# Adjacency stage: a static slot blended from two edge blocks, an extra pass only where both are needed, and TensorE products of constants ahead of the edges

**Trace summary.** How to read it: one execution, slowest core, us unless ns; L and a number is a source line. 1 busy time by engine, 2 the same in 40 slices (tenths; PEclk the granted TensorE clock), 3 DMA queues, 4 the chain that set the end, 5 groups by cost and what they waited for, 6 DMA issues and landing times.

```text
span 2203.3 us, 30580 instructions
## 1 busy us (share of the span) xinstructions
PE 2134.1 (97%) x10662; PEld 1874.0 (85%) x10662; DVE 1544.1 (70%) x2664; ACT 1083.6 (49%) x2032; POOL 592.1 (27%) x1036
## 2 busy tenths in 40 slices
PE   8999985899999999999999999999999999999999
PEld 8999964597688888888888888888888888888888
DVE  8964575464876677777777776677777777776665
ACT  6952352453644454445554544454445555544453
POOL 4500001111133322223332233322223332233320
PEclk9999985999999999999999999999999999999999
DMA  2002022510111111111111111111111111111111
GB/s 66 2 10 68 1 87 84 160 33 30 34 48 39 44 39 39 39 62 39 39 39 44 48 48 44 39 39 39 46 56 39 39 44 39 48 53 39 39 39 57
DMA packets 71022, 101.35 MB, mean 46 GB/s; under 512 B 5847, under 2 KB 41255, under 8 KB 70871
## 3 DMA queue, kind: packets, MB, share of 16 engines
q1 hardware_dynamic: 67523, 93.70, 13.6%
q0 software_dynamic: 3040, 5.19, 0.8%
q10 hardware_dynamic: 308, 0.51, 0.1%
HBM read 91.63 MB, written 7.74 MB: 45 GB/s over the span
## 4 chain that ended last, share of the span: by engine, by line
PE 76%; DVE 0%; issue 0%; ACT 0%
PE psum L690 25%; PE psum L691 25%; PE psum L692 25%; PE psum L2345 1%; PE psum L2236 0%; PE psum L2226 0%; ACT w_forms_hi L2077 0%; ACT f_rows L684 0%; DVE x_rows L2525 0%; DVE stats L653 0%; PE psum L2243 0%; DVE norm_shift L646 0%; DVE x_rows L2492 0%; DVE hidden L2409 0%; ACT w_forms_hi L2075 0%
## 5 line engine op out<-in xcount | busy, mean ns | idle before, releaser
L690 PE MATMUL psum<-w_hi,hidden_hi 128*125 128x512 f32 x1280 | 503.9, 394 | 2.4 <-issue 2.4
L692 PE MATMUL psum<-w_hi,hidden_lo 128*125 128x512 f32 x1280 | 505.2, 395 | 0.0
L691 PE MATMUL psum<-w_lo,hidden_hi 128*125 128x512 f32 x1280 | 505.0, 395 | 0.0
L691 PE MATMUL psum<-x_forms_lo,w_forms_hi 128*128 128x418 f32 x1260 | 445.4, 353 | 0.0
L2492 DVE SCALAR_TENSOR_TENSOR x_rows<-psum,leaf_by_token,x_rows 125x512 f32<-125x512 f32 x320 | 234.0, 748 | 255.2 <-PE psum L692 255.2
L2018 POOL TENSOR_TENSOR w_forms<-w_raw 128x128 f32<-128x128 f32 x189 | 104.8, 583 | 1121.8 <-PE psum L692 579.5
L2116 ACT ACTIVATE hidden<-psum 128x418 f32<-128x418 f32 x315 | 162.0, 514 | 488.1 <-PE psum L692 485.9
L690 PEld LDWEIGHTS psum<-w_hi,hidden_hi 128*125 128x125 f32 x1280 | 237.8, 186 | 58.8 <-issue 2.7
L692 PEld LDWEIGHTS psum<-w_hi,hidden_lo 128*125 128x125 f32 x1280 | 237.1, 185 | 59.1
L691 PEld LDWEIGHTS psum<-w_lo,hidden_hi 128*125 128x125 f32 x1280 | 237.5, 186 | 54.4
L2465 DVE TENSOR_TENSOR hidden_lo<-hidden,hidden_hi 128x418 fp32r<-128x418 f32 (+1 forms) x384 | 255.2, 691 | 21.2 <-ACT hidden_hi L2138 21.2
(11 more groups left out here) (381 smaller groups left out, 3438.8 us busy)
## 6 DMA issues: line engine op xcount, KB each, us to landing
w_raw<-in_w SPq DMA_DIRECT2D x127, 512.0 KB, 3.7
expert_raw<-in_experts SPq DMA_DIRECT2D x8, 1024.0 KB, 5.8
expert_results_d<-expert_results SPq DMA_DIRECT2D x16, 160.0 KB, 4.8
c_rows_d<-c_rows SPq DMA_DIRECT2D x10, 250.0 KB
x_rows<-in_x SPq DMA_DIRECT2D x5, 448.0 KB
W_raw<-in_gnn_W SPq DMA_DIRECT2D x4, 512.0 KB, 4.4
W_raw<-in_gnn_W SPq DMA_DIRECT2D x1, 2048.0 KB, 9.4
b_by_token<-in_b SPq DMA_DIRECT2D x8, 256.0 KB, 3.8
```

The source lines that it names most:

```text
L690: t.matmul(out, stat[0], mov[0], start=start, stop=False, skip_group_check=again)
L691: t.matmul(out, stat[0], mov[1], start=False, stop=False, skip_group_check=again)
L692: return t.matmul(out, stat[1], mov[0], start=False, stop=stop, skip_group_check=again)
```

**Starting point.**

| | kernel before |
|---|---|
| median of 3 runs | 2203.53 us (2201.79 to 2205.0) |
| profiled execution | span 2203.3 us |
| PE busy over the span | 2134.1 us (97%) |
| DVE, ACT, POOL busy over the span | 1544.1, 1083.6, 592.1 us |
| 0 to 10 us of the span: PE, DVE busy | 3.34, 7.05 us |
| 50 to 60 us: PE, DVE, ACT, POOL busy | 10.00, 10.00, 9.32, 6.21 us |
| 110 to 120 us: PE, DVE, ACT, POOL busy | 10.00, 9.86, 9.89, 5.55 us |
| L412 column_onehot, DVE, x30 | 30.7 us, mean 1022 ns |
| L423 column_onehot_more, DVE, x90 | 27.5 us, mean 306 ns |
| L594 low_weighted, ACT, x120 | 38.3 us, mean 401 ns |
| L515 and L522, PE, products of x between sets | 6.0 us x40, 9.9 us x80 |

**Reference program.**

```python
src = randint(0, 1250, (20000,)); dst = randint(0, 1250, (20000,))
order = argsort(dst); src, dst = src[order], dst[order]
# layer 0: agg = segment_sum(x[src], dst)                -> A0[src, dst] += 1
# layer 1: agg = segment_sum(x[src] * weight, dst)       -> A1[src, dst] += weight
```

**Modification.**

- A window now has three picked blocks: first, third, second (PICKS). The first static slot takes, on each partition, the edge of the first block where that edge lies inside the window, and the edge of the third block elsewhere (`blend`); the second slot is the second block.
- The run-time pass of a set (`more`, `more_used_of`) is taken only where some window of the set has a partition on which the edges of the first and of the third block both lie inside, or has more than three blocks. A product of ones with `overlap` counts the former. The pass of set n-1 comes after the static work of set n on all engines, and drains lag by two sets. The buffers of the pass are single instead of double.
- The order of the preparation: keys are picked before low parts; ScalarE instead of VectorE copies `by_block`; VectorE has about a dozen more small operations on 125 x 90 or 125 x 180 elements.
- The closing product of a bank has 2 columns instead of 128.
- `keep_busy`: 40, 4, 10 and 8 products of a 128 x 128 tile of zeros in four places of TensorE's preparation.

```diff
+PICKS = (0, 2, 1)
...
-    c[:, C_COL:C_LOW] = np.arange(COLUMNS)
+    c[:, C_COL:C_LOW] = np.arange(1, COLUMNS + 1)
...
-    c[:, C_W2K:C_SEL] = KEY * np.arange(1, NW + 1)
-    c[:, C_SEL:C_Q] = (2 * p[:, None, None] + np.arange(2)[:, None] - np.arange(SLOTS)).reshape(128, 2 * SLOTS)
+    c[:, C_W2K:C_SEL] = KEY * np.arange(1, NW + 1) - 1
+    c[:, C_SEL:C_Q] = (2 * p[:, None, None] + np.arange(2)[:, None] - np.array(PICKS)).reshape(128, 2 * len(PICKS))
...
+            v.wait_ge(turned, KEY_PICKED)
+            s.then(v.tensor_tensor(place[:, :, :], picked(PICK_KEY, slice(0, 2)),
+                                   g.w2k[0:EB, :].unsqueeze(1).to_broadcast([EB, 2, NW]), ALU.subtract))
+            s.then(v.scalar_tensor_tensor(out=inside[:, :, :], in0=place[:, :, :], scalar=float(COLUMNS + 1),
+                                          in1=place[:, :, :], op0=ALU.is_lt, op1=ALU.mult))
+            s.then(v.scalar_tensor_tensor(out=third_key[:, :], in0=inside[:, 0, :], scalar=0.0,
+                                          in1=inside[:, 1, :], op0=ALU.is_le, op1=ALU.mult))
+            s.mark(v.tensor_tensor(g.pair_key[:, :, 0], inside[:, 0, :], third_key[:, :], ALU.max))
+            at.first_in = s.mark(v.tensor_single_scalar(first_in[:, :], inside[:, 0, :], 0.0, ALU.is_gt))
+            at.keys = s.mark(v.tensor_tensor(g.pair_key[:, :, 1], picked(PICK_KEY)[:, 2, :], g.w2k[0:EB, :],
+                                             ALU.subtract))
+
+            def columns_of(n):
+                windows = slice(n * SET, (n + 1) * SET)
+                shape = [EB, SET_PAIRS, COLUMNS]
+                v.tensor_tensor(E[:, n % RING], g.columns[0:EB, :].unsqueeze(1).to_broadcast(shape),
+                                g.pair_key[:, windows, :].rearrange("p w u -> p (w u)").unsqueeze(2).to_broadcast(shape),
+                                ALU.is_equal).then_inc(column_made, 1)
+
+            def lows_of(n):
+                windows = slice(n * SET, (n + 1) * SET)
+                shape = [EB, SET_PAIRS, 128]
+                v.tensor_tensor(L[:, n % RING], g.lows[0:EB, :].unsqueeze(1).to_broadcast(shape),
+                                g.pair_low[:, windows, :].rearrange("p w u -> p (w u)").unsqueeze(2).to_broadcast(shape),
+                                ALU.is_equal).then_inc(low_made, 1)
+
+            def blend(a, to):
+
+                first, third = two[:, a, 0, :], two[:, a, 1, :]
+                s.mark(v.tensor_tensor(first_part[:, a], first, first_in[:, :], ALU.mult))
+                s.then(v.scalar_tensor_tensor(out=third_part[:, a], in0=first_in[:, :], scalar=0.0, in1=third,
+                                              op0=ALU.is_equal, op1=ALU.mult))
+                return s.mark(v.tensor_tensor(to, first_part[:, a], third_part[:, a], ALU.add))
...
+            def more(n):
+                with v.Fori(0, extra[n % LOAD]):
+                    more_made_of(n, lambda j: late_low[:, n * SET + j:n * SET + j + 1],
+                                 lambda j: late_key[:, n * SET + j:n * SET + j + 1], lambda j: 0.0)
+                    blocks = load_rest(v, rest, n)
+                    lo = load_first(v, first, n)
+                    with v.Fori(0, blocks) as k:
+                        more_made_of(n, lambda j: g.by_block[:, 1, bass.ds(lo[j] + k + len(PICKS), 1)],
+                                     lambda j: g.by_block[:, 0, bass.ds(lo[j] + k + len(PICKS), 1)],
+                                     lambda j: float(KEY * (n * SET + j + 1) - 1))
+
+            s.wait(at.keys)
+            columns_of(0)
+            v.wait_ge(pair_copied, LOW_COPIED)
+            at.lows = blend(0, g.pair_low[:, :, 0])
+            s.wait(at.lows)
+            lows_of(0)
+            v.wait_ge(pair_copied, WEIGHT_COPIED)
+            at.weights = blend(1, g.pair_w[:, :, 0])
+            at.overlap = s.mark(v.scalar_tensor_tensor(out=overlap[:, :], in0=inside[:, 1, :], scalar=0.0,
+                                                       in1=first_in[:, :], op0=ALU.is_gt, op1=ALU.mult))
+            s.mark(v.tensor_tensor(late_low[:, :], two[:, 0, 1, :], first_in[:, :], ALU.mult))
+            at.late = s.mark(v.tensor_copy(late_key[:, :], place[:, 1, :]))
             for n in range(NSETS):
-                pairs = pairs_of(n)
-                windows = slice(n * SET, n * SET + pairs // SLOTS)
-                if n == 0:
...
-                v.reg_mov(need, m)
-                with v.Fori(0, extra[n % LOAD]) as k:
-                    lo = load_first(v, first, n)
-                    v.wait_ge(more_used, v.snap(need))
-                    for j in range(pairs // SLOTS):
-                        b = lo[j] + k
-                        v.tensor_scalar(L_more[:, n % 2, j, :], g.lows[0:EB, :],
-                                        g.by_block[:, 1, bass.ds(b + SLOTS, 1)], None, ALU.is_equal)
-                        ins = v.tensor_scalar(E_more[:, n % 2, j, :], g.columns[0:EB, :],
-                                              float(KEY * (n * SET + j + 1)),
-                                              g.by_block[:, 0, bass.ds(b + SLOTS, 1)], ALU.add, ALU.is_equal)
-                    ins.then_inc(more_made, 1)
-                    v.reg_add(m, m, 1)
-                    v.reg_add(need, m, 1)
+                if n:
+                    if n >= RING:
+                        v.wait_ge(used, n - RING + 1)
+                    lows_of(n)
+                    if n > 1 and (n - 1) % LOAD == 0:
+                        extra = load_extra(v, regs[(n - 1) // LOAD % 2], n - 1)
+                    columns_of(n)
+                    if n == 1:
+                        v.wait_ge(turned, OVERLAPS)
+                        s.then(v.tensor_tensor(beyond[:, :], beyond[:, :], g.psum[0:1, PICK_WEIGHT, OVER_AT:OVER_AT + NW],
+                                               ALU.add))
+                        s.then(v.tensor_reduce(most[:, 1], beyond[:, :].rearrange("o (g j) -> o g j", j=SET), X, ALU.max))
+                        at.counted = s.then(v.tensor_single_scalar(g.extra[:, :], most[:, 1], 1.0, ALU.min))
+                        v.wait_ge(blocks_copied, 3)
+                        extra = load_extra(v, regs[0], 0)
+                    more(n - 1)
...
+            def keep_busy(count):
+                for _ in range(count):
+                    t.matmul(g.psum[:, 7, 0:128], g.zeros[:, :], g.zeros[:, :], start=True, stop=True)
+
+            t.wait_ge(g.steps.semaphore, at.zeroed)
+            keep_busy(40)
             t.wait_ge(g.steps.semaphore, at.spread)
             for a in range(4):
                 ins = t.matmul(g.psum[0:NW, 1, a * EQ:(a + 1) * EQ], spread[:, a, :], g.ident[0:EQ, 0:EQ],
                                start=True, stop=True)
             ins.then_inc(turned, 1)
 
+            keep_busy(4)
             t.wait_ge(tables_loaded, 32)
             t.wait_ge(g.steps.semaphore, at.keyed)
             rows = [keylow[:, 0, :], keylow[:, 1, :], wraw[:, :]]
@@ -475,6 +549,7 @@
                                       g.ident[0:EQ, 0:EQ])
             ins.then_inc(turned, 1)
 
+            keep_busy(10)
             t.wait_ge(g.steps.semaphore, at.diag)
             t.matmul(g.psum[0:EQ, 2, 0:NW], g.ones[0:NW, 0:EQ], diag[:, :],
                      start=True, stop=True).then_inc(turned, 1)
@@ -482,21 +557,45 @@
             t.transpose(g.psum[0:1, ROWS, 0:NW], lohi[:, 0:1], g.ident[0:NW, 0:NW])
             t.transpose(g.psum[0:1, ROWS, NW:2 * NW], span[:, :], g.ident[0:NW, 0:NW]).then_inc(turned, 1)
 
+            keep_busy(8)
             t.wait_ge(g.steps.semaphore, at.chosen)
-            for to, of in ((PICK_LOW, rows[1]), (PICK_KEY, rows[0]), (PICK_WEIGHT, rows[2])):
+            for to, of in ((PICK_KEY, rows[0]), (PICK_LOW, rows[1]), (PICK_WEIGHT, rows[2])):
                 for h in range(2):
                     ins = t.matmul(picked(to), of[:, h * EB:(h + 1) * EB],
                                    chosen[:, h, :, :].rearrange("q u w -> q (u w)"), start=h == 0, stop=h == 1)
...
+            def finish(n):
+                with t.Fori(0, extra[n % LOAD]):
+                    more_used_of(n)
+                    blocks = load_rest(t, rest, n)
+                    with t.Fori(0, blocks):
+                        more_used_of(n)
+                for which in range(2):
+                    ins = t.matmul(bank(n, which)[:, 0:2], g.zeros[0:EB, :], g.zeros[0:EB, 0:2], start=False, stop=True,
+                                   skip_group_check=True)
+                ins.then_inc(summed, 1)
...
+            for k, of, second, ready in ((0, PICK_LOW, g.pair_low, LOW_PICKED), (1, PICK_WEIGHT, g.pair_w, WEIGHT_PICKED)):
+                a.wait_ge(turned, ready)
+                a.activation(two[:, k], picked(of, slice(0, 2)), ACT.Copy).then_inc(pair_copied, 1)
+                a.activation(second[:, :, 1], picked(of)[:, 2, :], ACT.Copy).then_inc(pair_copied, 1)
...
-                if n >= 1:
-                    drain(n - 1)
```

(169 more changed lines are left out.)

25 lines of the change are left out of this document (3 added, 22 removed).

**Forecast.** TensorE and VectorE were taken to bound the sets, both losing work: 72 us for 29 sets, 4 for passes, 3 for handovers, 79 instead of 99.8; with 1.5 us at the start, 2203.5 less 22 is 2181 us, between 2174 and 2190.

**After the run.** The edit cost 8.5% of the run time.

The changed kernel takes 2394.99 us (median of 4 runs, 2381.77 to 2395.86) against 2203.07 us before (4 runs): a ratio of 1.0854, 95% interval 1.0827 to 1.088. It is 8.5% slower.

What follows compares the result with a forecast made beforehand.

Steps and rivals of the forecast that it cites:

- I expect 4 passes to stay and 26 to go: Run-time passes of the 30 sets: 26 of 30 vanish, so a set falls from 3.44 to about 2.5 us.
- how often the first and the third block collide: Windows holding over 250 edges: some 4 in 100, about one set in eight, need a pass.
- The strongest way to the other side: Rival: blending, counts on four engines and single buffers hold sets at 3.5 us, about 2208 us; same 0.03, slower 0.02.
- The later stages: After the sets: all follow TensorE and move along unchanged, next stage starting near 99.5 us.
- the forecast for the sets: Second set to next stage: 29 sets in 79 us instead of 99.8, a gain of about 21 us.
- TensorE's work: In the sets: 72 us for 29 sets at about 2.5 us each, plus 4 us for four passes.
- the 3 us allowed: In the sets: 3 us added for handovers between engines that no longer hide.
- One floor: GpSimd's two operations of 1.01 us a set: a floor of 2.0 us, under TensorE's 2.5 us.
- The constants: Products in TensorE's preparation pauses: first set fast from the start, second set at about 20.5 us, a gain of 1.5 us.

**Why the prediction was wrong.**

The prediction was 2181 us, a gain of 1% with a chance of 0.95 for faster. The kernel came out at 2394.99 us, 8.5% slower.

**The main cause.** The run-time loops (`Fori`) run their body once even when the count is zero. The edges ask for 3 passes for blocks past the static slots; the trace shows 60, two in each of the 30 sets. With a test in front of the loops and nothing else changed, 3 passes were left and the kernel took 2187.92 us, 0.7% faster than the one before. Why the loop does so, whether it compares only at its end, no trace here shows.

**The step that failed** was "I expect 4 passes to stay and 26 to go" of the 30 passes before: all 30 stayed and 30 more came. Its first half, how often the first and the third block collide, was estimated at one set in eight; the edges give three of 30. The second half, that a count of zero takes a pass away, was never argued. The trace of before could not show it: every count there is exactly 1 (90 operations, 30 passes, 30 sets), so a loop that may run zero times and one that always runs once look the same. Of the two kernels only the changed one relies on a zero, and it relies on it twice, once inside the other, which makes two passes a set and not one.

**What a needless pass costs.** With the inner loop taken out, so one pass a set in single buffers, the kernel took 2221.73 us; the second pass made it 2394.99. The second pass waits in the only buffer for the first, which stands behind the next set's products on TensorE, while VectorE's later work stands behind the second pass. A set went from 3.44 to 9.97 us, and VectorE waited 146.1 us for TensorE before making passes. With two buffers and all 60 passes it waited 3.9 us and the kernel took 2252.77 us. So the 189.4 us by which the next stage, the product with A0, starts later can be laid out along the runs: the intended saving, -19.3 us (121.89 to 102.55, with the tests); the bare work of 57 passes, +66.9 (102.55 to 169.49, with two buffers; 1.5 us of it a later second set); the waits on the single buffer with the lower clock that they bring, +141.8 (169.49 to 311.30).

**The clock** in the sets is the part that the prediction left out of both outcomes. There the granted clock was 1.00 before and 0.74 after, with TensorE busy 69% of the time. Kept busy by products of zeros ahead of the second passes it had 0.92 and the kernel took 2349.65 us in one run, so about 45 us of the loss pass through the clock. The trace agrees here with the Trainium skill, TensorE: Matmul & The Clock Gate, Part 1, which says that "the default state is throttled, and activity releases the throttle" and gives 1.2 and 2.4 GHz as the two states: 3.10 and 1.64 us for the same twelve products.

**The strongest way to the other side** was well chosen in kind and far too small. It named single buffers and the counts read on four engines (the kernel reads them on three: VectorE, TensorE and ScalarE), but let them hold a set at 3.5 us and end at 2208 us, and it had no pass that runs in every set. With one pass a set in single buffers a set took 3.98 us, with two 9.97 us. It was 187 us short of the measured time.

**What held.** The later stages moved along unchanged (2081.4 and 2082.7 us from the next stage to the end). Where the passes are really skipped, the forecast for the sets was near: next stage at 102.55 us against 99.5, a total of 2187.9 against 2181, and a gain of 16 us in place of 22. From the second set to the next stage 79 us were forecast and 81.8 measured there. TensorE's work was right, 76 us forecast and 76.1 measured from 20 to 102 us; the waits were more than the 3 us allowed, 5.9 us in that stretch. One floor was mis-sized: GpSimd's two weightings of a set were put at 2.0 us, from 1.01 us each, and took 1.257 us each there, busy 69.4 us in a stretch of 78. TensorE waited for them only 1.3 us in all, so how much of the 2.8 us is GpSimd's stays open. The constants were given a part in 1.5 us; put alone into the kernel before, they moved the next stage by 1.7 us, but in the profile of the changed kernel they did not show: there the clock was 0.50 from 8 to 20 us all the same and the second set started at 22.03 us, where 20.5 were forecast.

**What to carry to other kernels.**

Before you count on a run-time loop to skip work, look whether a count of zero occurs in the trace at all; if every count is one or more, nothing there shows that the body can be skipped, and a test in front of the loop is worth its price (with tests on three engines in every set the kernel took 2187.92 us, without them 2394.99). Work that is guarded because it is rare is often also given thin buffers, because it is rare; if the guard fails, both multiply. Price the failure of the guard as the rival, with the single buffer's chain written out across engines, and add TensorE's clock to it, since a chain that leaves TensorE idle can slow the products too (twelve of them took 3.10 in place of 1.64 us here).

**What the runs showed of the hardware.**

- The granted clock in the profile's rows could not be relied on here before its first change: in the kernel with the tests and without the constants it reads 1.00 from 12 to 20 us, while the last four products of the picks (270 columns) took 2.01 us at 14.85 us; the kernel with the tests and the constants ran the same four in 1.07 us at a granted 1.00, the changed kernel in 2.00 us at 0.50. The pace tells the level, the row does not.
- With the same constants and the same preparation, the granted clock fell at about 8 us in the changed kernel (0.50 from 8 to 20 us) and only after 12 us in the one with the tests (1.00 from 8 to 12, 0.94 to 16, 0.50 to 20). The other three kernels with these constants and without tests were at 0.50 from 12 us on as well. What decides between the two was not found.
- GpSimd's weighting of 125 x 128 took 1022 ns on average from 22 to 122 us before, and 1257 ns in the kernel with the tests, where VectorE's comparison on two SBUF tiles (L420) took up to 1159 ns instead of 1018 to 1034 before. A single weighting took 597 to 2187 ns there, 594 to 1438 before. The Trainium skill, SBUF — State Buffer, section SBUF: two separate sides, says that a VectorE operation with two SBUF inputs and a GpSimd operation that reads SBUF take a shared port pair in turn, each for its whole length. The spread fits that, but no run here took one of the two away.
